# The rotation loop of a graph-and-attention layer: seven levels without the empty columns, Pool's diagonal and copies taken out, two turns unrolled

### Which function is being tuned?

```python
xn = layernorm(x)                                  # x: 6250 x 256
x = x + xn @ rotations(edge_weight, src, dst) + attention(xn)
x = x + experts(layernorm(x))

def rotations(rots, idx_i, idx_j):                 # 200000 steps, one after the other
    mat = eye(256)
    for i, j, theta in zip(idx_i, idx_j, rots):
        c, s = cos(theta), sin(theta)
        ri, rj = mat[i], mat[j]
        mat = mat.at[i].set(c * ri - s * rj)
        mat = mat.at[j].set(s * ri + c * rj)
    return mat.T
```

### What does the change do?

Columns: N is strictly triangular, so the power of level k (N to the 2^k) has no entry in its first or last 2^k columns; from the fourth power level on these columns are neither multiplied nor copied (`gap`). Sum: it is begun on TensorE from two products, N turned and the identity, in place of a transposed N + I from VectorE. Keys: the row of keys is a transposition of a broadcast column on TensorE; the diagonal `zd` and the copies `parn` and `cur` of Pool are gone, since the parameters and N are held twice, for even and odd turns. One-hot: `FT` made by Pool is replaced by `own`, made by VectorE from the same parameters, unturned; whether a write is its row's last goes into the scale of ScalarE's copy of V. On VectorE the M update of the second batch comes behind the decoding and the indices. The loop's body holds two turns. The large tile of zeros is written behind the first fetches.

```diff
...
+
+        LAST = LEVELS - 1
+
+        def power(x, k):
+            if k == LAST:
+                return None, HI[:, x, 4 * P:5 * P]
+            t = QP[x][k % 2][:, :] if k < 4 else HI[:, x, (k - 4) * 2 * P:(k - 3) * 2 * P]
+            return t[:, 0:P], t[:, P:2 * P]
+
+        def gap(k):
+            return 1 << k if k >= 4 else 0
+
+        def turns(eng, body):
+            cnt = eng.value_load(nrun[0:1, 0:1], min_val=1, max_val=wr.MOST)
+            with eng.Fori(0, cnt) as j:
+                for b in range(2):
+                    body(j * 2 + b, b)
+            return cnt * 2
 
...
+                g.memset(zero[:, :, :], 0.0).then_inc(s_zero, 1)
+
+                def body(i, b):
+                    fetched(i + 2)
                     g.wait_ge(s_setup, i * 2 + 2); g.sem_inc(s_go, 1)
-                    g.tensor_copy(cur[:, :, :], nxt[:, :, :]).then_inc(s_cur, 1)
-                    g.wait_ge(s_pard, i + 2); g.sem_inc(s_go, 1)
-                    g.tensor_copy(parn[:, :, :], pard[:, :, :]).then_inc(s_par, 1)
-                    g.wait_ge(s_cur, i + 1)
-                    g.wait_ge(s_par, i + 2)
-                    g.wait_ge(s_zr, i + 1); g.sem_inc(s_go, 1)
-                    for x in X2:
-                        g.tensor_scalar(zd[:, x, :], ident[:, :], parn[:, x, Z:Z + 1], None, ALU.mult).then_inc(s_zd, 1)
-                    fetched(i + 2)
                     g.wait_ge(s_wts, i + 1); g.sem_inc(s_go, 1)
                     for x in X2:
-                        g.tensor_scalar(r1[:, :], rowk[:, :], cur[:, x, 0:1], cur[:, x, 2:3], ALU.is_equal, ALU.mult).then_inc(s_gc, 1)
-                        g.tensor_scalar(r2[:, :], rowk[:, :], cur[:, x, 1:2], cur[:, x, 3:4], ALU.is_equal, ALU.mult).then_inc(s_gc, 1)
-                        g.wait_ge(s_gc, i * 4 + 2 * x + 2); g.sem_inc(s_go, 1)
+                        g.tensor_scalar(r2[:, :], rowk[:, :], nxt[b][:, x, 1:2], nxt[b][:, x, 3:4], ALU.is_equal, ALU.mult).then_inc(s_gc, 1)
+                        g.wait_ge(s_own, i * 2 + (x + 1)); g.sem_inc(s_go, 1)
+                        g.tensor_scalar(r1[:, :], own[b][x][:, :], nxt[b][:, x, 4:5], None, ALU.mult).then_inc(s_gc, 1)
+                        g.wait_ge(s_gc, i * 4 + (2 * x + 2)); g.sem_inc(s_go, 1)
                         g.tensor_tensor(RR[x][:, :], r1[:, :], r2[:, :], ALU.add).then_inc(s_R, 1)
-                        g.wait_ge(s_R, i * 2 + x + 1); g.sem_inc(s_go, 1)
-                    for x in X2:
-
-                        g.wait_ge(s_dl, i * 2 + (x + 1)); g.sem_inc(s_go, 1)
-                        g.tensor_scalar(FT[x][:, :], row1[:, :], cur[:, x, 4:5], None, ALU.is_equal).then_inc(s_FT, 1)
...
+                turns(g, body)
 
             @block.tensor
             def _(pe):
-                def zrow(i):
-
-                    pe.wait_ge(s_zd, i * 2 + 2)
-                    pe.matmul(pv[:, D:2 * D], ones[:, :], zd[:, :, :].rearrange("p a b -> p (a b)"), start=True, stop=True).then_inc(s_zr, 1)
-
-                def n_transposed(x):
-                    pe.transpose(pq[x][:, 0:P], NN[x][:, :], ident[:, :]).then_inc(s_nt, 1)
-
-                def st_begun(x):
-
-                    pe.transpose(pst[x][:, 0:P], NI[x][:, :], ident[:, :]).then_inc(s_sp, 1)
-                cnt = pe.value_load(nrun[0:1, 0:1], min_val=1, max_val=wr.MOST)
+                def put(out, lhsT, rhs, start=True):
+                    return pe.matmul(out, lhsT, rhs, start=start, stop=True, skip_group_check=True)
+
+                def zrow(i, b, zx_done=None, vs_done=None):
+                    pe.wait_ge(s_par, i + 1)
+                    if zx_done is not None:
+                        pe.wait_ge(s_zx, zx_done)
+                        pe.wait_ge(s_vs, vs_done)
+                    for x in X2:
+                        last = pe.transpose(pv[:, D + x * P:D + (x + 1) * P], par[b][:, x, Z:Z + 1].to_broadcast([P, P]), ident[:, :])
+                    last.then_inc(s_zr, 1)
+
+                def n_turned(x, i, b):
+                    pe.wait_ge(s_setup, i * 2 + (x + 1))
+                    pe.transpose(pq[x][:, 0:P], NN[b][x][:, :], ident[:, :]).then_inc(s_nt, 1)
+
+                def sum_begun(x, b):
+                    put(pst[x][:, 0:P], NN[b][x][:, :], ident[:, :])
+                    put(pst[x][:, 0:P], ident[:, :], ident[:, :], start=False).then_inc(s_sp, 1)
+
+                def level(x, i, b, k):
+                    if k == 0:
+                        pe.wait_ge(s_q, i * 2 + (x + 1))
+                        qk, pk = NT[x][:, :], NN[b][x][:, :]
+                    else:
+                        pe.wait_ge(s_p[x], i * LAST + k)
+                        qk, pk = power(x, k)
+                    z = gap(k + 1)
+                    if k < LAST - 1:
+                        put(pq[x][:, z:P], pk, qk[:, z:P])
+                        put(pq[x][:, P:2 * P - z], qk, pk[:, 0:P - z]).then_inc(s_lv, 1)
+                    elif k == LAST - 1:
+                        put(pq[x][:, 0:P - z], qk, pk[:, 0:P - z]).then_inc(s_lv, 1)
+                    if k:
+                        pe.wait_ge(s_st, i * (2 * LEVELS) + (2 * (k - 1) + x + 1))
+                        put(pst[x][:, gap(k):P], pk, ST[x][:, gap(k):P], start=False).then_inc(s_sp, 1)
+
+                def chain_v(x, i, b):
...
+                    pe.matmul(pv[:, 0:D], WT[:, x, 1, :], M[:, 1, :], start=False, stop=True).then_inc(s_v, 1)
+
+                def chain_d(x, i, b):
+
+                    pe.wait_ge(s_vs, i * 2 + (x + 2))
+                    for r in range(2):
+                        last = pe.matmul(pd[r][:, 0:D + 1], own[1 - b][x][:, r * P:(r + 1) * P], V[1 - b][x][:, :], start=True, stop=True)
+                    last.then_inc(s_dl, 1)
+
+                pe.wait_ge(s_c, 11)
+                zrow(0, 0)
...
+                            zrow(i + 1, 1 - b, i + 1, i * 2 + 1)
+                            chain_v(0, i, b)
...
+                def v_kept(x, i, b):
+                    a.wait_ge(s_v, i * 2 + (x + 1))
+                    a.activation(V[1 - b][x][:, 0:D], pv[:, 0:D], ACT.Copy, scale=V[1 - b][x][:, D:D + 1]).then_inc(s_vs, 1)
 
...
+
+                def power_kept(x, i, k):
+                    a.wait_ge(s_lv, i * (2 * LAST) + (2 * k + x + 1))
+                    z = gap(k + 1)
+                    if k == LAST - 1:
+                        out, src = HI[:, x, 4 * P:5 * P - z], pq[x][:, 0:P - z]
+                    elif k < 3:
+                        out, src = QP[x][(k + 1) % 2][:, z:2 * P - z], pq[x][:, z:2 * P - z]
+                    else:
+                        out, src = HI[:, x, (k - 3) * 2 * P + z:(k - 2) * 2 * P - z], pq[x][:, z:2 * P - z]
+                    a.activation(out, src, ACT.Copy).then_inc(s_p[x], 1)
+
+                def sum_kept(x, i, k):
+                    a.wait_ge(s_sp, i * (2 * LEVELS) + (2 * k + x + 1))
+                    a.activation(ST[x][:, gap(k):P], pst[x][:, gap(k):P], ACT.Copy).then_inc(s_st, 1)
...
+                    zrow, p, n = zx[:, x, :], par[b], nxt[b]
                     for k, q in enumerate((Z, QO, QL)):
-                        last = v.scalar_tensor_tensor(q3[:, k, :], zrow, parn[:, x, q:q + 1], zrow, ALU.is_lt, ALU.mult)
+                        last = v.scalar_tensor_tensor(q3[:, k, :], zrow, p[:, x, q:q + 1], zrow, ALU.is_lt, ALU.mult)
                     last.then_inc(s_dc, 1)
-                    v.wait_ge(s_dc, base + (5 * x + 1))
-                    v.tensor_reduce(pred[:, :], q3[:, :, :], AX.X, ALU.max).then_inc(s_dc, 1)
-                    v.wait_ge(s_dc, base + (5 * x + 2))
-                    v.tensor_tensor(nxt[:, x, 0:2], pred[:, 0:2], parn[:, x, FS:FO + 1], ALU.max)
-                    v.tensor_copy(nxt[:, x, 2:4], parn[:, x, CO:SO + 1])
-                    v.tensor_scalar(nxt[:, x, 4:5], pred[:, 2:3], parn[:, x, Z:Z + 1], parn[:, x, D1:D1 + 1], ALU.is_equal, ALU.mult).then_inc(s_dc, 1)
-
-                def matrix(x, base):
-
-                    zrow = zx[:, x, :]
-                    v.wait_ge(s_dc, base + (5 * x + 3))
-                    v.tensor_scalar(e1[:, :], zrow, nxt[:, x, 0:1], nxt[:, x, 2:3], ALU.is_equal, ALU.mult)
-                    v.tensor_scalar(e2[:, :], zrow, nxt[:, x, 1:2], nxt[:, x, 3:4], ALU.is_equal, ALU.mult).then_inc(s_dc, 1)
-                    v.wait_ge(s_dc, base + (5 * x + 4))
-                    v.tensor_tensor(NN[x][:, :], e1[:, :], e2[:, :], ALU.add).then_inc(s_dc, 1)
-                    v.wait_ge(s_dc, base + (5 * x + 5))
-                    v.tensor_tensor(NI[x][:, :], NN[x][:, :], ident[:, :], ALU.add).then_inc(s_setup, 1)
-
-                def m_update(x, i2):
-
-                    v.wait_ge(s_dl, i2 + (x + 1))
-
+                    v.wait_ge(s_dc, base + 1)
+                    v.tensor_reduce(pred[x][:, :], q3[:, :, :], AX.X, ALU.max).then_inc(s_dc, 1)
+                    v.wait_ge(s_dc, base + 2)
+                    v.tensor_copy(n[:, x, 2:4], p[:, x, CO:SO + 1])
```

(216 more changed lines are left out.)

39 lines of the change are left out of this document (10 added, 29 removed).

### Where does the old version spend its time?

One profiled execution on the slowest core, in us unless ns is written; L12 is line 12 of the kernel. 1 busy time (PEld: TensorE's weight loads), 2 busy tenths in 40 slices (PEclk: granted clock), 3 DMA queues, 4 the chain that ended last, 5 costly groups with the idle time before them and its releaser, 6 DMA issues. The chain is left out here.

```text
span 2503.2 us, 42482 instructions
## 1 busy us (share of the span) xinstructions
PE 2032.3 (81%) x13740; PEld 1343.2 (54%) x13740; DVE 1521.6 (61%) x3741; ACT 1129.9 (45%) x2930; POOL 882.0 (35%) x997
## 2 busy tenths in 40 slices
PE   2767888764588888888888699999995049999997
PEld 0222333321488888888887355555553026666665
DVE  5898888851688888888888355555554003444443
ACT  1645666673355555555555255555552012222221
POOL 1111111100677777777777000000000732333221
PEclk9889999988799999999999899999997569999998
DMA  2000000002300000000000111121110242222220
GB/s 84 23 21 25 27 28 28 26 31 111 130 0 0 0 0 0 0 0 0 0 0 0 42 50 50 52 58 56 52 42 25 77 149 72 78 85 85 73 69 7
DMA packets 69316, 103.87 MB, mean 41 GB/s; under 512 B 15560, under 2 KB 58253, under 8 KB 68439
## 3 DMA queue, kind: packets, MB, share of 16 engines
q1 hardware_dynamic: 48531, 71.97, 8.7%
q0 software_dynamic: 20672, 30.38, 4.3%
HBM read 57.48 MB, written 49.98 MB: 43 GB/s over the span
## 5 line engine op out<-in xcount | busy, mean ns | idle before, releaser
L957 ACT ACTIVATE st_F<-st_ps_s 125x512 f32<-125x512 f32 x400 | 206.6, 604 | 126.1 <-PE st_ps_s L895 126.1
L1248 ACT ACTIVATE at_F<-at_ps_s 128x500 f32<-128x500 f32 x400 | 202.7, 599 | 129.2 <-PE at_ps_s L1124 129.2
L301 ACT ACTIVATE PQ<-pq 128x256 f32<-128x256 f32 x552 | 202.2, 366 | 109.6 <-PE pq L239 46.6
L1618 PE MATMUL ex_y<-ex_w,ex_hT 128*128 128x256 f32 (+1 forms) x1024 | 227.5, 380 | 0.0
L243 PE MATMUL pss<-ST,PQ 128*128 128x128 f32 x1104 | 217.2, 284 | 0.0
L1608 PE MATMUL ex_h<-ex_XT,ex_w 128*128 128x465 f32 (+1 forms) x512 | 211.1, 573 | 1.7 <-DMA ex_w<-in_w 1.7
L1618 PEld LDWEIGHTS ex_y<-ex_w,ex_hT 128*128 128x128 f32 (+1 forms) x1024 | 187.4, 185 | 32.5 <-issue 3.2
L1694 DVE TENSOR_TENSOR ex_yo<-ex_y,ex_b 128x256 f32<-128x256 f32 x64 | 27.2, 424 | 265.2 <-PE ex_y L1618 264.3
L303 ACT ACTIVATE ST<-pss 128x128 f32<-128x128 f32 x644 | 177.4, 276 | 13.8 <-PE pss L243 7.8
L1090 POOL TENSOR_TENSOR at_xs<-at_xs,aw_bp 125x512 f32<-125x512 f32 x25 | 31.9, 1277 | 430.3 <-DMA at_xs<-in_x 430.3
L237 PE MATMUL pq<-PQ 128*128 128x128 f32 x920 | 177.7, 275 | 0.0
(11 more groups left out here) (352 smaller groups left out, 4950.4 us busy)
## 6 DMA issues: line engine op xcount, KB each, us to landing
ex_w<-in_w SPq DMA_DIRECT2D x16, 1024.0 KB, 9.6
write_rows<-st_big SPq DMA_DIRECT2D x1, 7812.5 KB
ex_xr<-expert_rows SPq DMA_DIRECT2D x8, 903.0 KB
st_xs<-in_x POOLq DMA_DIRECT2D x50, 125.0 KB, 2.4
xT_tiles<-st_XK POOLq DMA_DIRECT2D x50, 125.0 KB, 2.4
at_xT<-xT_tiles SPq DMA_DIRECT2D x25, 250.0 KB
at_xs<-in_x SPq DMA_DIRECT2D x25, 250.0 KB
x_rows<-x SPq DMA_DIRECT2D x25, 250.0 KB
```

The source lines that it names most:

```text
L301: a.activation(PQ[x][(k + 1) % 2][:, 0:w, :].rearrange("p a b -> p (a b)"), pq[x][:, 0:w * P], ACT.Copy).then_inc(s_p[x], 1)
L957: a.activation(F[g][h][0:T, :], S[h][0:T, :], ACT.Square).then_inc(a_sq, 1)
L1248: a.activation(F[n % 2][h][:, :, :].rearrange("p g t -> p (g t)"), S[h][:, 0:2 * TW], ACT.Square).then_inc(a_sq, 1)
L1618: last = pe.matmul(p_y[n % 2][0:m, 0:C], hT[:, f, j * P:j * P + m], w2s[:, b, f, :], start=(f == 0), stop=(f == FC - 1))
```

### What were the times without the change?

| of the profiled execution | |
|---|---|
| its own time | 2504.91 us (span 2503.2 us) |
| TensorE busy | 2032.3 us, 81% |
| VectorE busy | 1521.6 us, 61% |
| ScalarE busy | 1129.9 us, 45% |
| Pool busy | 882.0 us, 35% |
| granted clock, mean of the span | 0.938 |
| in the loop, stretch 900 to 1160 us: TensorE, VectorE, ScalarE, Pool busy | 229.5, 207.8, 147.8, 203.4 us |
| granted clock in that stretch | 1.00 |
| copies of powers, L301 | 552, mean 366 ns |

### What did the forecast say?

The four-engine ring of the rotation loop bounds the kernel; with VectorE binding next, 15.6 us a turn falls by 1.4 to about 14.2, 64 us over 46 turns, plus about 5 at the start: 2438 us, range 2408 to 2470.

### What happened to the run time?

The kernel now needs 1.1% less time.

The kernel with the change takes 2478.63 us (median of 4 runs, 2477.28 to 2483.32) against 2508.15 us; the ratio is 0.9886, interval 0.9869 to 0.9903. It is faster by 29.5 us where about 69 were predicted, and the time lies outside the predicted range.

A forecast was written before the change was run, and what follows sets the result against it.

The forecast's parts named there:

- Taking the diagonal out of the ring frees up to 1.8 us a turn.: Rotation loop: the row of keys needs only VectorE's decoded words, so TensorE gains up to 1.8 us a turn.
- VectorE binds next, in the ring through the second update, moved behind decoding and indices: 12 us of its work and 2.1 us of product and copies, 14.2 us a turn.: Loop: found, update, rows, found, decode, indices, update about 12 us; product, V copy, key copy add 2.1; about 14.2 a turn.
- VectorE loses some slowing by Pool.: VectorE's stream in the loop: sheds N plus identity (about 1.0 us) and some slowing by Pool, gains about as much.
- The left-out columns save 0.9 us of products a turn, of which half counts.: TensorE's products: 544 columns fewer a turn, at 0.22 us per 128, save 0.9 us; half counted, as levels await ScalarE's copies.
- TensorE then wants 13.7 us.: TensorE in the loop: after the diagonal's wait, columns, sum products and turned keys are counted, some 13.7 us a turn.
- About 5 us at the start.: Before the loop: zeroing the big tile behind the first fetches and the shorter start give about 5 us.

### Why was the prediction wrong?

The main cause, outright: the wait for Pool's diagonal (1.8 us a turn) went, but VectorE's two M updates now came too late. For the first of a turn TensorE stood still 1.2 us, ahead of the second chain's V product, and the second left at most 0.4 us of room. A turn of the loop fell from 15.61 to 15.08 us and not to 14.2. Two things made the updates late, their order in VectorE's stream and Pool's row work, which slows VectorE beside it; taking away either frees the time: with both updates put back in their old places the kernel took 2426.2 us in place of 2478.6; with Pool's row work over a sixteenth of its columns, at the new order, 2430.5 us. Both then run TensorE at 99% and a turn of 13.94 to 14.00 us.

- *Taking the diagonal out of the ring frees up to 1.8 us a turn.* Right. Put alone into the kernel before it brought 51 us (2457.7 against 2508.6 us), 1.07 us a turn. The rest of the change, as it stands, gave 21 us of that back.
- *VectorE binds next, in the ring through the second update, moved behind decoding and indices: 12 us of its work and 2.1 us of product and copies, 14.2 us a turn.* This is the step that failed, in two ways. First, the 12 us were mis-sized: from VectorE's first comparison to the end of the second update one turn took 13.3 us, and with 1.9 us ahead of it this ring alone came to 15.2 us. With Pool's row work over a sixteenth of its columns the same work took 11.6 us, so 12 us were enough without Pool's slowing and 1.3 us short with it. Second, another ring of the same length was not looked at: the first update, too, was moved, behind the one-hots and N of the same function, and TensorE stood 1.2 us a turn for it. With the second update alone moved back the kernel took 2473.6 us, 5 us less, hardly clear of noise; with the first alone 2458.2 us, 20 less; with both 2426.2, 52 less. So the order of both updates together cost 52 us, and moving either alone shows less than half of it.
- *VectorE loses some slowing by Pool.* Wrong for the place that counts. Pool's row work now starts together with VectorE's first comparisons, where it had started 0.86 us behind them. Pool keeps its distance of 3.3 us from VectorE's indices in both kernels; the comparisons came to lie on it, 3.3 us behind the indices in place of 2.5, with the second update moved in between. Three comparisons take 1.32 to 1.43 us, against 0.88 with Pool's work cut; one of the two one-hots behind them takes 0.73 to 0.82 us in place of 0.34. From the first comparison to the end of the first update that is 5.27 us against 4.03. (Over the loop the one-hots are slowed less than in the kernel before, 0.45 us each on average against 0.57, and the comparisons more, 0.47 against 0.37.) The Trainium skill, page "SBUF — State Buffer", section "Who interferes with whom", says that a VectorE instruction with two SBUF inputs contends with a GpSimd instruction that reads SBUF, and that `tensor_scalar` in a mode that takes both port pairs does too. The trace agrees for the comparisons, which have two SBUF inputs, with the numbers just given; the one-hots, a `tensor_scalar`, are slowed too, but no trace here shows which mode they run in.
- *The left-out columns save 0.9 us of products a turn, of which half counts.* Wrong: they save nothing. With all columns put back on top of the early updates, where TensorE is full and would have shown it, the kernel took 2424.5 us against 2426.2. The three products of a level take 0.67 us whether those of the powers have 128, 112 or 96 columns: the starts of the weight loads keep their pitch of 0.11 us, two loads a product, and the weights have 128 columns in every case. That the loads are what holds the narrow products is read from this pitch and not shown by a run of its own. The price of 0.22 us per 128 columns, which the prediction took from 256 against 128 columns, does not go on below 128. The Trainium skill, page "TensorE: Matmul & The Clock Gate", section "LDWEIGHTS (loading the stationary operand)", lets the time of a load go with the columns of the weights; an estimate by its formula is 107 ns for 128. The trace agrees with 0.11 us from load to load.
- *TensorE then wants 13.7 us.* Nearly: 13.94 us measured when full, though the half of 0.9 us that was taken off for columns was worth nothing. The kernel before, its wait of 1.8 us taken off, wanted 15.6 - 1.8 = 13.8, so the change as a whole saved TensorE no work.
- *About 5 us at the start.* The loop started 3.7 us earlier, and 2.6 us were lost again behind it, where the chain from the last weights to the stored M got longer.

That the kernel got faster was right, and for the reason given, the diagonal; the size was off by VectorE's work and the two rings through it. The change's other parts, the sum begun on TensorE and the one-hot `own` made by VectorE, had no run of their own.

### What carries over to other kernels?

When a wait is taken out of a ring of engines, list for every product that reads a shared result where its writer now stands in its engine's stream, each of them and not only the one that moved furthest; the one with the least slack sets the new turn. A moved instruction also shifts what runs beside what, so ask which work of another engine the delayed instructions will now meet: here Pool's row work cost VectorE up to 1.7 us of its 13.3. Before cutting columns, look at the pitch of the weight loads: here narrower products kept the same pitch, and 544 columns fewer a turn were worth nothing.

### What was not expected of the hardware?

- fp32 products of 64 to 112 columns on 128 x 128 weights take the same place in TensorE's stream as one of 128, 0.22 to 0.23 us, recorded as two instructions; the kernel's time did not move with 544 columns a turn more (2424.5 against 2426.2 us).
- Three VectorE comparisons of 128 x 128 with two SBUF inputs take 0.88 us where Pool's `tensor_scalar` covers 16 columns, and 1.32 to 1.43 us beside Pool's `tensor_scalar` over 256 columns; cutting Pool's row work to 16 columns was worth 48 us in 46 turns.
- A loop body of two turns in place of one showed no price on TensorE, which is busy 99% through it once nothing holds it up.
